# Decoder layer with routed experts: the threshold search on two exact numbers, candidates counted by VectorE and by ScalarE's sign sums

## The chip, the cores and the metric

The kernel runs on one core of a Trainium2 chip, as one program that is launched once. The time is device microseconds for the whole program. Engines are named TensorE (PE), VectorE (DVE), ScalarE (ACT), GpSimd (POOL) and SyncE (SP, which only issues DMAs here).

## What is computed

A decoder layer over 128 sequences of 64 tokens of 128 numbers (8192 tokens): self attention with 16 heads and a time bias, cross attention over a context of the same shape, and a layer of 8 experts. Only the choice of the experts' tokens matters here:

```python
cap = max(1, T // E)                      # 8192 // 8 = 1024
xt = x.reshape(T, D)
logits = xt @ Wg
probs = jax.nn.softmax(logits, axis=-1)
pT = probs.T
_, top_idx = jax.lax.top_k(pT, cap)
sel = jnp.zeros((E, T), dtype=bool).at[jnp.arange(E)[:, None], top_idx].set(True)
...
for e in range(E):
    gate = jnp.where(tok2exp == e, weights, 0.0)
    h = jax.nn.gelu(xt @ W1[e], approximate=False) @ W2[e]
    out = out + gate[:, None] * h
```

Each expert takes the 1024 tokens with its largest probabilities. To know them the kernel needs, for each expert, the 1024th largest of 8192 probabilities, exactly; ties at that value are settled by the tokens' order.

## The kernel before

The program has three parts, one after the other: self attention, cross attention and `routing_and_experts`. The first two run in a software pipeline over 16 units of 8 sequences and are not touched. Their last product is `lg`, the logits of all tokens, with 128 tokens on the partitions and 64 tiles of tokens times 8 experts along a row.

`routing_and_experts` then runs in stages that follow each other:

1. Softmax: VectorE and ScalarE make the probabilities `pr`. Eight DMAs on SyncE's queue spread them into `prx`: each expert has 16 partitions, each of them 512 columns, so that a partition holds 512 probabilities of one expert. Behind them the same queue asks for the experts' weights.
2. The threshold search. A probability as a float32 between 0 and 1 has 30 bits that count, and for positive floats the order of the bit patterns is the order of the numbers. The search fixes two bits of the threshold in each of 15 rounds, from the top. In a round there are three candidates: the bits so far with 01, 10 and 11 added (`candx`). For each the kernel counts how many columns of a partition reach it; a matmul with `sameh`, which is 1 where two partitions belong to one expert, adds the 16 partitions' counts; the largest candidate that at least 1024 probabilities reach is the new threshold (`thrx`).
3. A chain of small operations, mostly on VectorE, from the copy of the threshold (`thr_rows`) to `slots`, the place of each token among the sorted ones.
4. GpSimd scatters 64 tiles of tokens into `sorted_rows` in memory, in an order set by `slots`.
5. 71 tiles of sorted rows are loaded, go through their expert's two matmuls, and are scattered into the output.

Each engine has one program in written order, and semaphores join them; nothing is rearranged. In a round before, VectorE writes the candidates (L1247), counts candidates 1 and 2 over 512 columns (L1251, L1253) and the third over 256 (L1255); GpSimd compares the other 256 columns with the third (L1113), and ScalarE adds up those hits (L1198, a copy with a sum). TensorE adds over the partitions (L1138, and L1139 for ScalarE's part). VectorE compares with 1024 (L1259), picks the candidates that passed (L1260) and takes the largest (L1261). `then(...)` lets VectorE wait for its own instruction before it goes on:

```python
then(nc.vector.tensor_scalar(flagx[:, :], ps_c[:, 0, 0:3], float(CAP), None, ALU.is_ge))
then(nc.vector.copy_predicated(reached[:, :], flagx[:, :], candx[:, :]))
then(nc.vector.tensor_reduce(thrx[:, :], reached[:, :], AX.X, ALU.max))
```

An instruction with `accum_out` also leaves the sum over its row; in the trace it is followed by a short instruction on the same engine that reads the accumulator (DVE_READ_ACCUMULATOR, ACTIVATION_READ_ACCUMULATOR).

Of the kernel before, what the change touches and what calls it, by code (L numbers as in the profile page):

```python
# [33 lines left out]
SHARE = CAP // 4  # L34
# [969 lines left out]

def routing_and_experts(nc, a, m, out):


    with ExitStack() as stack:
# [32 lines left out]
        prx = s.sb("prx", [P, CAP // 2])  # L1041
        hitx = s.sb("hitx", [P, CAP // 2])
        hitp, hita = (s.sb(n, [P, CAP // 2 - SHARE]) for n in ("hitp", "hita"))
        thrx = s.sb("thrx", [P, 1])
        candx, reached = (s.sb(n, [P, 3]) for n in ("candx", "reached"))
        cntx = s.sb("cntx", [P, 4], F16)
        sameh = s.sb("sameh", [P, P], F16)
        flagx = s.sb("flagx", [P, 3], I32)
        levels = s.sb("levels", [P, 3 * ROUNDS], I32)
        thr_rows = s.sb("thr_rows", [P, P])  # L1050
        cands_ready, third_found, third_counted = (s.sem(n) for n in ("cands_ready", "third_found", "third_counted"))
# [36 lines left out]

        @block.sync
        def _(sp):  # L1090
# [3 lines left out]
            sp.dma_start(levels[:, :], a["threshold_levels"].partition_broadcast(P)).then_inc(tables, 16)  # L1094
# [14 lines left out]
        def _(pool):  # L1109
            pool.wait_ge(probs_moved, 16 * E)  # L1110
# [78 lines left out]
        def _(act):  # L1189
            act.wait_ge(shifted_logits, 1)  # L1190
            nc.scalar.activation(lg[:, :, :], lg[:, :, :], ACT.Exp).then_inc(exp_ready, 1)

            for i in range(ROUNDS):
                act.wait_ge(third_found, i + 1)
                if i:
                    act.wait_ge(third_counted, i)
                with nc.allow_low_precision(reason=EXACT):
                    nc.scalar.activation(hita[:, :], hitp[:, :], ACT.Copy, accum_out=cntx[:, 3:4]).then_inc(third_counted, 1)  # L1198

            act.wait_ge(third_counted, ROUNDS)  # L1200
            nc.scalar.activation(hita[:, 0:1], hitp[:, 0:1], ACT.Gelu)
# [12 lines left out]
        def _(dve):  # L1214
# [20 lines left out]
            then(nc.vector.memset(thrx[:, :], 0.0))  # L1235

# [6 lines left out]
            then(nc.vector.tensor_copy(sameh[:, :], same[:, :]))  # L1243
            nc.vector.tensor_copy(m.rows[:, :, :, INDEX].rearrange("p u q -> p (u q)").bitcast(I32), index[:, :]).then_inc(rows_done, 1)
            dve.wait_ge(probs_moved, 16 * E)
            for i in range(ROUNDS):
                nc.vector.tensor_tensor(candx[:, :].bitcast(I32), levels[:, 3 * i:3 * i + 3], thrx[:, :].bitcast(I32).broadcast_to([P, 3]),  # L1247
                                        ALU.bitwise_or).then_inc(cands_ready, 1)
                dve.wait_ge(cands_ready, i + 1)
                with nc.allow_low_precision(reason=EXACT):  # L1250
                    then(nc.vector.tensor_scalar(hitx[:, :], prx[:, :], candx[:, 0:1], None, ALU.is_ge, ALU.add, accum_out=cntx[:, 0:1]))  # L1251
                with nc.allow_low_precision(reason=EXACT):
                    then(nc.vector.tensor_scalar(hitx[:, :], prx[:, :], candx[:, 1:2], None, ALU.is_ge, ALU.add, accum_out=cntx[:, 1:2]))  # L1253
                with nc.allow_low_precision(reason=EXACT):
# [198 lines left out]
```

## Time and profile before

| | |
|---|---|
| median of three runs | 1029.75 us (1028.71 to 1030.11) |
| the profiled execution's own time | 1030.21 us |
| its span, first to last instruction | 1028.4 us |
| busy: TensorE, VectorE, ScalarE, GpSimd | 77%, 69%, 46%, 41% of the span |
| chain that ended last, largest shares by line | GpSimd L1121 (scatter into `sorted_rows`) 6%; TensorE L1177 2%, L1171 2%; VectorE's counts L1253 1%, L1251 1%, L1255 1% |
| threshold search, first candidates to `thr_rows` | 762.68 to 811.21 us |

The shares of busy time are means over the whole span, and most of it is attention. What the search costs is read from its own stretch. The chain that ended last is given there in shares of the whole span; the search has many short lines in it.

### The profile page before, as it was taken

Reading aid. Unit: us, or ns where it says so; the run is one execution under the profiler, and the core shown is the slowest. Engines: PE = TensorE matmul, PEld = TensorE weight load, DVE = VectorE, ACT = ScalarE, POOL = GpSimd, SP = SyncE. Lnnn points to the kernel's source line nnn. Section 1 sums busy time; section 2 is a strip of 40 time slices with the busy share of each in tenths; the row PEclk is TensorE's granted clock in tenths of the full one; section 3 lists DMA queues with packets and bytes.
Section 4 is the critical chain, followed back from the end, with each engine's and each line's share of the span. In section 5 each row is a group of like instructions: output and inputs, shape, how many; then the busy total and the mean of one; then the engine's idle time right before and its main releaser. Section 6 shows DMA issues by size and latency. Waiting matters only on the chain. (4 is left out here: it accounts for less than half of the span.)

```text
span 1028.4 us, 20846 instructions
## 1 busy us (share of the span) xinstructions
PE 790.5 (77%) x6660; PEld 595.7 (58%) x6692; DVE 706.6 (69%) x1596; ACT 469.7 (46%) x896; POOL 420.9 (41%) x660
## 2 busy tenths in 40 slices
PE   4999999999999767999999999999510000019994
PEld 2677667666767545777777777777410000009884
DVE  4788788888878555788888888877358850007773
ACT  3655565556555324665666666675211100004441
POOL 5321231122120255555555444532212137756775
PEclk9999999999999968999999999999755555559997
DMA  4800000000000364000001000000020001123331
GB/s 133 199 22 11 10 10 20 10 10 20 1 1 1 62 95 80 22 12 22 21 20 41 20 20 20 10 1 2 1 98 0 0 21 53 53 68 86 103 101 41
DMA packets 49575, 39.17 MB, mean 38 GB/s; under 512 B 7779, under 2 KB 42981, under 8 KB 49265
## 3 DMA queue, kind: packets, MB, share of 16 engines
q1 hardware_dynamic: 44912, 29.83, 12.1%
q0 software_dynamic: 4320, 8.53, 2.5%
q8 instruction: 29, 0.48, 0.2%
q10 hardware_dynamic: 288, 0.13, 0.1%
q14 instruction: 26, 0.20, 0.1%
HBM read 20.69 MB, written 13.78 MB: 34 GB/s over the span
## 5 line engine op out<-in xcount | busy, mean ns | idle before, releaser
L899 DVE TENSOR_REDUCE self_mx<-self_sc 128x16 f32<-128x1024 f32 x64 | 78.4, 1225 | 31.6 <-PE self_sc L497 31.1
L373 POOL TENSOR_SCALAR kx<-self_kt,gmask,bkg 128x512 f32<-128x512 f32 x32 | 24.4, 772 | 173.6 <-ACT self_kt L742 173.6
L1166 PE MATMUL bank<-consts,e_xn 128*128 128x128 f32 x71 | 20.7, 292 | 93.9 <-DVE e_xn L1333 93.9
L790 ACT ACTIVATE cross_pts<-cross_pt 128x512 f32<-128x512 f32 x128 | 69.1, 590 | 48.8 <-PE cross_pt L512 48.7
L790 ACT ACTIVATE self_pts<-self_pt 128x512 f32<-128x512 f32 x128 | 69.0, 591 | 42.7 <-PE self_pt L512 42.3
L1333 DVE TENSOR_SCALAR e_xn<-row 128x128 f32<-128x128 f32 x71 | 26.0, 367 | 87.3 <-DMA row<-sorted_rows 86.7
L899 DVE TENSOR_REDUCE cross_mx<-cross_sc 128x16 f32<-128x1024 f32 x64 | 78.4, 1225 | 9.6 <-PE cross_sc L497 5.5
L1126 POOL DMA_INDIRECT out_dram<-orow,row x71 | 70.0, 986 | 32.2 <-DVE orow L1340 17.9
L906 DVE TENSOR_TENSOR self_sh<-self_sc,self_mx 128x1024 f32<-128x1024 f32 x64 | 78.4, 1225 | 6.9
L906 DVE TENSOR_TENSOR cross_sh<-cross_sc,cross_mx 128x1024 f32<-128x1024 f32 x64 | 78.2, 1223 | 4.7
L1121 POOL DMA_INDIRECT sorted_rows<-rows,slots x64 | 62.0, 969 | 47.4 <-DVE slots L1320 28.2
L1206 ACT ACTIVATE e_xt<-bank 128x128 f32<-128x128 f32 x71 | 19.7, 278 | 114.9 <-PE bank L1166 114.9
L512 PE MATMUL cross_pt<-consts,cross_sh 128*128 128x128 f32 x512 | 68.0, 276 | 4.5 <-DVE cross_c L927 3.1
L512 PEld LDWEIGHTS cross_pt<-consts,cross_sh 128*128 128x128 f32 x512 | 57.9, 142 | 22.6 <-issue 22.2
L547 PE MATMUL cross_pv<-cross_pts,vb 128*36 128x128 f32 x1024 | 69.0, 277 | 0.0
L547 PE MATMUL self_pv<-self_pts,vb 128*36 128x128 f32 x1024 | 68.5, 276 | 0.1
L512 PE MATMUL self_pt<-consts,self_sh 128*128 128x128 f32 x512 | 67.1, 274 | 1.8 <-DVE ctx L927 1.4
L512 PEld LDWEIGHTS self_pt<-consts,self_sh 128*128 128x128 f32 x512 | 57.4, 140 | 16.8 <-issue 16.7
L497 PE MATMUL cross_sc<-kx,qx 64*128 64x256 f32 x512 | 66.6, 380 | 0.0
L497 PE MATMUL self_sc<-kx,qx 64*128 64x256 f32 x512 | 66.6, 380 | 0.0
L1166 PEld LDWEIGHTS bank<-consts,e_xn 128*128 128x128 f32 x71 | 10.2, 144 | 96.7 <-issue 92.9
L727 ACT ACTIVATE qx<-cross_job,bqs 32x512 f32<-32x512 f32 x62 | 42.2, 681 | 52.2 <-PE cross_job L572 51.0
(232 smaller groups left out, 1959.5 us busy)
## 6 DMA issues: line engine op xcount, KB each, us to landing
sorted_rows<-pad SPq DMA_DIRECT2D x1, 4686.0 KB, 23.0
row<-sorted_rows SPq DMA_DIRECT2D x71, 66.0 KB, 1.9
self_xin<-x_tiles_dram SPq DMA_DIRECT2D x16, 256.0 KB, 2.8
cross_xin<-x_rows_dram SPq DMA_DIRECT2D x16, 256.0 KB, 2.8
ctxt<-ctx SPq DMA_DIRECT2D x62, 64.0 KB, 2.4
cross_ct<-ctx_turned_dram SPq DMA_DIRECT2D x11, 256.0 KB, 2.5
w<-w_dram SPq DMA_DIRECT2D x2, 1024.0 KB, 6.2
early<-ctx_turned_dram SPq DMA_DIRECT2D x5, 256.0 KB, 7.2
```

Of the source, the lines that this page charges most:

```text
L373: nc.gpsimd.tensor_scalar(m.kx[:, fu, :, g, :], keys_of(f).rearrange("p (b k) -> p b k", b=UB), m.gmask[:, g:g + 1], m.bkg[:, n_att, g:g + ...
L497: last = nc.tensor.matmul(sc[c % 2][:, jj, :, b, :], m.qx[r, u, 2 * c + b, :, :], m.kx[r, u, 2 * c + b, :, :], start=False, stop=(b == 1))
L512: last = nc.tensor.transpose(pt[:, jj, g, :], sh[:, c % 2, G * jj + g, :], m.ident[:, :])
L547: last = nc.tensor.matmul(pv[64 * jj:64 * jj + 4 * OW, g, :], m.vb[:, u, c, 2 * g + jj, :, :, :].rearrange("p b c w -> p (b c w)"), pts[:, ...
L727: nc.scalar.activation(m.qx[r, fu, :, c % 2, :], job[r, :].rearrange("p (b q) -> p b q", b=UB), ACT.Identity, bias=m.bqs[r, n_att:n_att + ...
L790: nc.scalar.activation(pts[:, c % 2, jj, :, :], pt[:, jj, :, :], ACT.Exp).then_inc(exp_ready, 1)
L899: nc.vector.tensor_reduce(mx[:, c % 2, :], scores_of(c), AX.X, ALU.max).then_inc(max_ready, 1)
L906: nc.vector.tensor_tensor(sh[:, c % 2, :, :].rearrange("p h (b k) -> p (h b) k", b=2), scores_of(c), mx[:, c % 2, :].unsqueeze(2).broadcas ...
L1121: nc.gpsimd.indirect_dma_start(m.sorted, bass.IndirectOffsetOnAxis(ap=slots[:, t:t + 1], axis=0), m.rows[:, t // UT, t % UT, :], None).the ...
L1126: nc.gpsimd.indirect_dma_start(out, bass.IndirectOffsetOnAxis(ap=row[:, c, INDEX:ROW].bitcast(I32), axis=0), orow[:, c, :], None, bounds_c ...
L1166: nc.tensor.transpose(px[n % 2], xn[:, n % 2, :], m.ident[:, :]).then_inc(xt_ready, 1)
L1333: nc.vector.tensor_scalar(xn[:, n % 2, :], row[:, c, 0:D], row[:, c, MEAN:MEAN + 1], row[:, c, RSTD:RSTD + 1], ALU.subtract, ALU.mult).the ...
```

## The change

The 30 bits of a probability are split into two numbers that a float32 holds exactly: `high`, the upper 16 bits (as a whole number, with 14 zeros below), and `low`, the lower 14. VectorE masks and converts for `high`, masks for `low`; GpSimd converts `low`. Eight rounds search `high`. Then `both = (high - threshold) + low`, and seven rounds search that for the lower bits. The candidates are now ordinary sums: a step times the number of candidates that passed, plus a base. The tables hold each candidate lowered by half a unit, so that no number equals one.

The counting is divided anew. VectorE counts candidate 1 over 512 columns and candidate 2 over the first 256. ScalarE takes the other 256 columns of candidate 2 and all 512 of candidate 3, as sums of the sign of (candidate - number). A sum of signs s over n columns means (n - s) / 2 numbers above, so TensorE adds three products: constants (`sameh` with `fullx`), VectorE's counts (`sameh`), and the sign sums with `halfh`, which is -0.5 times `sameh`. GpSimd no longer counts.

After the matmuls VectorE compares the three totals with 1024 and sums the result in the same instruction (`jump`: 0 to 3 passed). One more instruction makes the next candidates: `jump` times the step, plus a base that GpSimd has prepared one round ahead. GpSimd keeps the running threshold in `thrx` and adds the next table row to it (`basex`). Where the digit changes, after the eighth round, and at the end, VectorE waits for GpSimd's threshold. `then` waits between VectorE's counts are gone.

```diff
         @block.gpsimd
+            pool.wait_ge(prepared, 6)
+            nc.gpsimd.tensor_copy(low[:, :], lowi[:, :]).then_inc(prepared, 1)
             for i in range(ROUNDS):
-                pool.wait_ge(cands_ready, i + 1)
-                nc.gpsimd.tensor_scalar(hitp[:, :], prx[:, SHARE:], candx[:, 2:3], None, ALU.is_ge).then_inc(third_found, 1)
+                pool.wait_ge(jumped, i + 1)
+                so_far = None if starts_digit(i) else thrx[:, i:i + 1]
+                nc.gpsimd.tensor_scalar(thrx[:, i + 1:i + 2], jump[:, i % 2:i % 2 + 1], digit_step(i), so_far, ALU.mult,
+                                        *(() if so_far is None else (ALU.add,))).then_inc(bases_found, 1)
+                pool.wait_ge(bases_found, bases_at(i))
+                if needs_base(i):
+                    nc.gpsimd.tensor_scalar(basex[:, (i + 1) % 2, :], levels[:, i + 2, :], thrx[:, i + 1:i + 2], None, ALU.add).then_inc(bases_found, 1)
...
         @block.tensor
...
             def count(i):
+                if i:
+                    pe.wait_ge(jumped, i)
+                nc.tensor.matmul(ps_c[:, 0, 0:3], sameh[:, :], fullx[:, :], start=True, stop=False)
                 pe.wait_ge(counts_ready, i + 1)
-                pe.wait_ge(third_counted, i + 1)
-                nc.tensor.matmul(ps_c[:, 0, 0:3], sameh[:, :], cntx[:, 0:3], start=True, stop=False)
-                nc.tensor.matmul(ps_c[:, 0, 2:3], sameh[:, :], cntx[:, 3:4], start=False, stop=True).then_inc(counted, 1)
+                nc.tensor.matmul(ps_c[:, 0, 0:2], sameh[:, :], cntx[:, 0:2], start=False, stop=False)
+                pe.wait_ge(signs_counted, i + 1)
+                nc.tensor.matmul(ps_c[:, 0, 1:3], halfh[:, :], cntx[:, 2:4], start=False, stop=True).then_inc(counted, 1)
...
         @block.scalar
...
+            act.wait_ge(tables, 16 * 4)
+            nc.scalar.activation(hita[:, -2:-1], levels[:, 0, 0:1], ACT.Sign)
             for i in range(ROUNDS):
-                act.wait_ge(third_found, i + 1)
-                if i:
-                    act.wait_ge(third_counted, i)
+                act.wait_ge(cands_ready, i + 1)
                 with nc.allow_low_precision(reason=EXACT):
-                    nc.scalar.activation(hita[:, :], hitp[:, :], ACT.Copy, accum_out=cntx[:, 3:4]).then_inc(third_counted, 1)
+                    nc.scalar.activation(hita[:, COLUMNS:COLUMNS + COLUMNS // 2], searched(i)[:, COLUMNS // 2:], ACT.Sign, bias=candidates(i)[:, 1:2], scale=-1.0,
+                                         accum_out=cntx[:, 2:3])
+                with nc.allow_low_precision(reason=EXACT):
+                    nc.scalar.activation(hita[:, 0:COLUMNS], searched(i), ACT.Sign, bias=candidates(i)[:, 2:3], scale=-1.0, accum_out=cntx[:, 3:4])\
+                        .then_inc(signs_counted, 1)
...
         @block.vector
...
+            then(nc.vector.tensor_scalar(digits[:, :], prx[:, :].bitcast(I32), HIGH_MASK, None, ALU.bitwise_and))
+            nc.vector.tensor_copy(high[:, :], digits[:, :]).then_inc(cands_ready, 1)
+            nc.vector.tensor_scalar(lowi[:, :], prx[:, :].bitcast(I32), LOW_MASK, None, ALU.bitwise_and).then_inc(prepared, 1)
             for i in range(ROUNDS):
...
+                    nc.vector.tensor_scalar(hitx[:, 0:COLUMNS], searched(i), candidates(i)[:, 0:1], None, ALU.is_ge, ALU.add, accum_out=cntx[:, 0:1])
...
+                    nc.vector.tensor_scalar(hitx[:, COLUMNS:COLUMNS + COLUMNS // 2], searched(i)[:, 0:COLUMNS // 2], candidates(i)[:, 1:2], None, ALU.is_ge, ALU.add,
+                                            accum_out=cntx[:, 1:2]).then_inc(counts_ready, 1)
                 dve.wait_ge(counted, i + 1)
+                nc.vector.tensor_scalar(passed[:, :], ps_c[:, 0, 0:3], float(CAP), None, ALU.is_ge, ALU.add, accum_out=jump[:, i % 2:i % 2 + 1])\
+                    .then_inc(jumped, 1)
+                if i + 1 == HIGH_ROUNDS:
+                    dve.wait_ge(prepared, 7)
+                    dve.wait_ge(bases_found, bases_at(HIGH_ROUNDS - 1))
+                    nc.vector.scalar_tensor_tensor(out=both[:, :], in0=high[:, :], scalar=thrx[:, i + 1:i + 2], in1=low[:, :],
+                                                   op0=ALU.subtract, op1=ALU.add).then_inc(cands_ready, 1)
+                elif i + 1 < ROUNDS:
+                    dve.wait_ge(jumped, i + 1)
...
+                        dve.wait_ge(bases_found, bases_at(i - 1) + 1)
+                        level = basex[:, i % 2, :]
+                    nc.vector.scalar_tensor_tensor(out=candx[:, (i + 1) % 2, :], in0=jump[:, i % 2:i % 2 + 1].broadcast_to([P, 3]), scalar=digit_step(i),
+                                                   in1=level, op0=ALU.mult, op1=ALU.add).then_inc(cands_ready, 1)
+            dve.wait_ge(bases_found, bases_at(ROUNDS - 1))
+            then(nc.vector.tensor_copy(thri[:, :], thrx[:, HIGH_ROUNDS:ROUNDS + 1:ROUNDS - HIGH_ROUNDS]))
+            then(nc.vector.tensor_tensor(thr_bits[:, :], thri[:, 0:1], thri[:, 1:2], ALU.bitwise_or))
```

The functions that give a round its numbers: `digit_step(i)` is the worth of the round's lowest bit, `starts_digit(i)` is true for i = 0 and i = 8 (rounds are counted from 0 in the code), whose candidates come straight from the table `levels`, `searched(i)` is `high` in the first eight rounds and `both` afterwards.

VectorE's program in one round before, from the candidates to the maximum, stood so (a bracket names the semaphores an instruction waits for; `step` is VectorE's own):

```order
L1247 TENSOR_TENSOR candx<-levels,thrx 128x3 [waits step]
L1251 TENSOR_SCALAR hitx,cntx<-prx,candx 128x512 [waits cands_ready]
L1253 TENSOR_SCALAR hitx,cntx<-prx,candx 128x512 [waits step]
L1255 TENSOR_SCALAR hitx,cntx<-prx,candx 128x256 [waits step]
L1257 COPY reached<-thrx 128x3
L1259 TENSOR_SCALAR flagx<-bank0 128x3 [waits counted,step]
L1260 COPY_PREDICATED reached<-flagx,candx 128x3 [waits step]
L1261 TENSOR_REDUCE thrx<-reached 128x1 [waits step]
```

After the change VectorE's program at the start of the search, from the arrival of the probabilities to the candidates of the third round, is this:

```order
L1297 TENSOR_SCALAR digits<-prx 128x512 [waits probs_moved]
L1298 CAST high<-digits 128x512 [waits step]
L1299 TENSOR_SCALAR lowi<-prx 128x512
L1303 TENSOR_SCALAR hitx,cntx<-high,levels 128x512 [waits cands_ready]
L1305 TENSOR_SCALAR hitx,cntx<-high,levels 128x256
L1308 TENSOR_SCALAR passed,jump<-bank0 128x3 [waits counted]
L1321 SCALAR_TENSOR_TENSOR candx<-jump,levels 128x3 [waits jumped]
L1303 TENSOR_SCALAR hitx,cntx<-high,candx 128x512 [waits cands_ready]
L1305 TENSOR_SCALAR hitx,cntx<-high,candx 128x256
L1308 TENSOR_SCALAR passed,jump<-bank0 128x3 [waits counted]
L1321 SCALAR_TENSOR_TENSOR candx<-jump,basex 128x3 [waits bases_found,jumped]
```

Eight instructions of a round have become four, three preparing ones stand ahead of the first count, and `high` releases ScalarE before the third of them.

Where the digit changes, VectorE's program after the change runs from the comparison of the eighth round into the first counts on `both`:

```order
L1308 TENSOR_SCALAR passed,jump<-bank0 128x3 [waits counted]
L1313 SCALAR_TENSOR_TENSOR both<-high,thrx,low 128x512 [waits bases_found,prepared]
L1303 TENSOR_SCALAR hitx,cntx<-both,levels 128x512 [waits cands_ready]
L1305 TENSOR_SCALAR hitx,cntx<-both,levels 128x256
L1308 TENSOR_SCALAR passed,jump<-bank0 128x3 [waits counted]
```

In place of small candidates there is one operation over 512 columns, and it waits for GpSimd's threshold (`bases_found`).

GpSimd's program after the change, at the start of the search:

```order
L1148 CAST low<-lowi 128x512 [waits prepared,probs_moved,tables]
L1152 TENSOR_SCALAR thrx<-jump 128x1 [waits jumped]
L1156 TENSOR_SCALAR basex<-levels,thrx 128x3 [waits bases_found]
L1152 TENSOR_SCALAR thrx<-jump,thrx 128x1 [waits jumped]
L1156 TENSOR_SCALAR basex<-levels,thrx 128x3 [waits bases_found]
```

One comparison of 256 columns in each round has become two operations of one and three columns, which wait for VectorE's comparison and not for the candidates.

## Rows read from the trace of the kernel before

**Rows 1.** Stages: time, busy us (instructions) by engine, granted clock, DMA.
```profile
core 0: us, PE busy (x) PEld busy (x) DVE busy (x) ACT busy (x) POOL busy (x), PEclk, DMA share, GB/s
762.00:812.00 50.00, 3.63 (x31) 2.14 (x31) 41.07 (x166) 9.20 (x32) 13.85 (x15) 0.50 0.11 42
...
837.00:925.00 88.00, 2.36 (x7) 1.64 (x8) 3.12 (x8) 1.10 (x4) 62.02 (x64) 0.50 0.18 56
```

**Rows 2.** Timeline, third round: start, duration, engine, line, operation, [idle before <- releaser].
```profile
769.17 0.16 DVE L1247 TENSOR_TENSOR candx<-levels,thrx 128x3 int32<-128x3 int32 x1
769.37 0.75 DVE L1251 TENSOR_SCALAR_CACHE_REDUCE hitx<-prx,candx 128x512 f32<-128x512 f32 x1
769.43 0.92 POOL L1113 TENSOR_SCALAR hitp<-prx,candx 128x256 f32<-128x256 f32 x1 [2.31 <-DVE candx L1247]
770.04 0.09 DVE L1251 DVE_READ_ACCUMULATOR hitx<-prx,candx 128x1 f16 x1
770.16 0.75 DVE L1253 TENSOR_SCALAR_CACHE_REDUCE hitx<-prx,candx 128x512 f32<-128x512 f32 x1
770.38 0.42 ACT L1198 ACTIVATE hita<-hitp 128x256 f32<-128x256 f32 x1 [2.72 <-POOL hitp L1113]
770.71 0.19 ACT L1198 ACTIVATION_READ_ACCUMULATOR hita<-hitp 128x1 f16 x1
...
770.96 0.48 DVE L1255 TENSOR_SCALAR_CACHE_REDUCE hitx<-prx,candx 128x256 f32<-128x256 f32 x1
771.36 0.08 DVE L1255 DVE_READ_ACCUMULATOR hitx<-prx,candx 128x1 f16 x1
...
771.50 0.19 PE L1138 MATMUL bank<-cntx,sameh 128*128 128x3 f16 x1 [3.02 <-DVE hitx L1255]
...
771.55 0.17 PE L1139 MATMUL bank<-cntx,sameh 128*128 128x1 f16 x1
771.82 0.16 DVE L1259 TENSOR_SCALAR flagx<-bank 128x3 int32<-128x3 f32 x1 [0.30 <-PE bank L1139]
...
772.41 0.16 DVE L1247 TENSOR_TENSOR candx<-levels,thrx 128x3 int32<-128x3 int32 x1
```

**Rows 3.** Timeline, ends of the search and start of the scatter.
```profile
762.68 0.16 DVE L1247 TENSOR_TENSOR candx<-levels,thrx 128x3 int32<-128x3 int32 x1 [3.28 <-DMA prx<-pr]
...
809.72 1.28 ACT L1201 ACT_TABLE_LOAD   x1
...
811.21 0.23 DVE L1262 COPY thr_rows<-thrx 128x128 f32<-128x128 f32 x1
...
837.35 1.48 POOL L1121 DMA_INDIRECT sorted_rows<-rows,slots  x1 [28.20 <-DVE slots L1320]
```

**Rows 4.** ScalarE's groups, shapes apart: busy us, mean ns, idle before and releasers.
```profile
L790 ACT ACTIVATE cross_pts<-cross_pt 128x512 f32<-128x512 f32 x128 | 69.1, 590 | 48.8 <-PE cross_pt L512 48.7
...
L727 ACT ACTIVATE qx<-cross_job,bqs 32x512 f32<-32x512 f32 x62 | 42.2, 681 | 52.2 <-PE cross_job L572 51.0
...
L1198 ACT ACTIVATION_READ_ACCUMULATOR hita<-hitp 128x1 f16 x15 | 2.9, 191 | 0.0
...
L1191 ACT ACTIVATE lg<-lg 128x512 f32<-128x512 f32 x1 | 0.6, 631 | 3.9 <-DVE lg L1228 3.9
```

**Rows 5.** VectorE's groups, shapes apart.
```profile
L1287 DVE TENSOR_TENSOR rank<-rank,want 128x512 f32<-128x512 f32 x1 | 0.7, 693 | 0.0
...
L1302 DVE CAST hotb<-hot 128x512 bf16<-128x512 f32 x1 | 0.4, 428 | 0.0
...
L1243 DVE CAST sameh<-same 128x128 f16<-128x128 f32 x1 | 0.2, 227 | 0.0
```

**Rows 6.** GpSimd's groups of small operations.
```profile
L360 POOL TENSOR_TENSOR cross_rstd<-cross_veps,minus_half 128x4 f32<-128x4 f32 x31 | 32.2, 1038 | 3.9 <-POOL cross_negmean L358 0.2
...
L357 POOL TENSOR_SCALAR cross_veps<-cross_moments 128x4 f32<-128x4 f32 x31 | 7.3, 236 | 135.1 <-DVE cross_moments L836 120.9 <-issue 9.5 <-POOL rows L426 4.7
```

**Rows 7.** Timeline, GpSimd and VectorE at the program's start.
```profile
8.83 2.02 POOL L126 MEMSET vb<- 128x2304 f32 x1
8.88 2.05 DVE L160 CAST dupb<-consts 128x128 bf16<-128x128 f32 x1
```

More of the change, by code:

```diff
@@ L33 @@
 ROUNDS = BITS // 2
-SHARE = CAP // 4
+HIGH_ROUNDS = 8
+LOW_BITS = BITS - 2 * HIGH_ROUNDS
+LOW_MASK = (1 << LOW_BITS) - 1
+HIGH_MASK = (1 << BITS) - 1 - LOW_MASK
+COLUMNS = CAP // 2
 PAIRS = B // 2
@@ L1002, with digit_step, starts_digit @@
 EXACT = "counts to 512, which float16 holds exactly"
+def digit_step(i):
+    return float(1 << LOW_BITS + 2 * (HIGH_ROUNDS - 1 - i)) if i < HIGH_ROUNDS else float(1 << 2 * (ROUNDS - 1 - i))
+def starts_digit(i):
+    return i in (0, HIGH_ROUNDS)
 def routing_and_experts(nc, a, m, out):
@@ L1087, in routing_and_experts, with needs_base, bases_at, searched @@
         block = stack.enter_context(nc.Block())
+        def needs_base(i):
+            return i + 2 < ROUNDS and not starts_digit(i + 1) and not starts_digit(i + 2)
+        def bases_at(i):
+            return i + 1 + len([j for j in range(i) if needs_base(j)])
+        def searched(i):
+            return (high if i < HIGH_ROUNDS else both)[:, :]
+        def candidates(i):
+            return levels[:, i, :] if starts_digit(i) else candx[:, i % 2, :]
         @block.sync
@@ L1232, in _ @@
             nc.vector.tensor_tensor(pr[:, :, :].rearrange("p e t -> p t e"), lg[:, :, :], wide(red[:, :]), ALU.mult).then_inc(probs_done, 1)
-            then(nc.vector.memset(thrx[:, :], 0.0))
             for ones_but_first in (carry, carryu, carryt):
@@ L1242, in _ @@
             dve.wait_ge(tables, 16 * 4)
-            then(nc.vector.tensor_copy(sameh[:, :], same[:, :]))
+            nc.vector.tensor_copy(sameh[:, :], same[:, :]).then_inc(prepared, 1)
+            nc.vector.tensor_scalar(halfh[:, :], same[:, :], -0.5, None, ALU.mult).then_inc(prepared, 1)
+            for k, full in enumerate((0, COLUMNS // 4, COLUMNS // 2)):
+                nc.vector.memset(fullx[:, k:k + 1], float(full)).then_inc(prepared, 1)
             nc.vector.tensor_copy(m.rows[:, :, :, INDEX].rearrange("p u q -> p (u q)").bitcast(I32), index[:, :]).then_inc(rows_done, 1)
@@ L1254, in _ @@
-                with nc.allow_low_precision(reason=EXACT):
-                    nc.vector.tensor_scalar(hitx[:, 0:SHARE], prx[:, 0:SHARE], candx[:, 2:3], None, ALU.is_ge, ALU.add, accum_out=cntx[:, 2:3])\
-                        .then_inc(counts_ready, 1)
-                then(nc.vector.tensor_copy(reached[:, :], thrx[:, :].broadcast_to([P, 3])))
-                dve.wait_ge(counted, i + 1)
-                then(nc.vector.tensor_scalar(flagx[:, :], ps_c[:, 0, 0:3], float(CAP), None, ALU.is_ge))
@@ L1425 @@
         "token_index": token_index,
-        "threshold_levels": np.array([v << (BITS - 2 - 2 * i) for i in range(ROUNDS) for v in (1, 2, 3)], np.int32),
+        "threshold_levels": np.array([v * digit_step(i) - (0.5 if i >= HIGH_ROUNDS else 0.5 * (1 << LOW_BITS))
+                                      for i in range(ROUNDS) for v in (1, 2, 3)], np.float32),
         "time_tile": np.concatenate([rows, rows]),
```

41 lines of the change are left out of this document (22 added, 19 removed).

## The prediction

> **What bounds the kernel now.** I read three views, in this order. The table of stages first: from 762 to 812 us, the threshold search, VectorE works 41.07 of 50 us, GpSimd 13.85, ScalarE 9.20, TensorE 3.63, and TensorE's granted clock is 0.50 (1.2 GHz) [rows 1]. In the stage from 837 on GpSimd works almost alone (62.02 of 88 us). So no other stage runs beside the search: the scatter needs the slots, the slots need the thresholds, and the experts need the scattered rows. What the search gains, the span gains. Second the timeline of one round [rows 2]. It is one chain: candidates at 769.17, three counts on VectorE one after the other, two matmuls at 771.50 and 771.55, the comparison at 771.82, two more small operations, the next candidates at 772.41. That is 3.24 us. GpSimd and ScalarE count a piece of the third candidate inside it and are done at 770.90, half a microsecond before VectorE, so they end nothing. Third the ends of the search: from the first candidates at 762.68 to the copy of the threshold at 811.21 [rows 3] it takes 48.53 us, 15 rounds of 3.235.
>
> **What a round costs afterwards.** I count from the moment the candidates stand.
>
> VectorE's branch. One count of 512 columns advances the engine by 0.79 us (769.37 to 770.16), one of 256 by 0.48 (770.96 to the end of its read at 771.44) [rows 2]. After the change it makes one of each instead of two and one. With 0.04 to start (candidates end at 769.33, the count starts at 769.37) that is 0.04 + 0.79 + 0.48 = 1.31. From there the rows give 0.06 to the first matmul, 0.05 to the second and 0.27 to the comparison: 1.31 + 0.38 = 1.69 to the comparison.
>
> ScalarE's branch is new on the chain: a sign sum of 256 columns and one of 512, in SBUF, with a bias that is a column of numbers. No such instruction is in the trace, so I build it. 256 columns took 0.42, 512 in SBUF 631 ns (the exponential) [rows 2, 4]. The bias column costs the difference between 681 and 590 ns, 0.09 [rows 4]. The read of the accumulator takes 191 ns and began 0.09 before its instruction's end (770.71 against 770.80) [rows 2, 4]. So the small one takes 0.51 - 0.09 + 0.19 = 0.61, the large one 0.72 - 0.09 + 0.19 = 0.82. If the second doesn't overlap the first one's read the sum is 1.43, if it overlaps as the read does, 1.34; nothing in the trace puts two accumulating instructions back to back on ScalarE, so I take the middle, 1.39. Starting after another engine's signal took 0.03 (ScalarE behind GpSimd, 770.35 to 770.38) to 0.10 (GpSimd behind VectorE, 769.33 to 769.43); I take 0.05. The matmul over the signs is the last in the group, so behind it come 0.06 + 0.27. That makes 0.05 + 1.39 + 0.33 = 1.77 to the comparison. It is 0.08 later than VectorE's branch: **ScalarE sets the round**, narrowly. The first matmul, over the constants, needs only the comparison before it, so it lies under the counts.
>
> The comparison with its sum. A counting instruction grows by (0.75 - 0.48) / 256 = 1.05 ns a column [rows 2]; at three columns it takes 0.21, its read begins 0.08 before its end (770.04 against 770.12) and lasts 0.09: 0.22 in all. Then 0.04 and 0.16 for the next candidates, one small instruction like the old one at 769.17. Old: 0.59 from comparison to candidates plus 0.16 (771.82, 772.41); new: 0.22 + 0.04 + 0.16 = 0.42.
>
> A round is therefore 1.77 + 0.42 = 2.19 us against 3.24; with VectorE's branch last it would be 1.69 + 0.42 = 2.11.
>
> GpSimd updates the threshold and the next base behind each comparison. Two small operations at about 236 ns [rows 6] and 0.10 to start are done 0.6 after it, and the base is due a whole round later, 2.2 us. Even at 1038 ns each, the dearest small row of GpSimd [rows 6], they need 0.10 + 2.1 = 2.2 and just about fit. So they are hidden inside the rounds by the counts, and on the path only where the digit changes and at the end.
>
> **The sum, from 762.68 on.** Preparation: masking, converting, masking again, each over 512 columns, before VectorE's first count. The nearest row is a conversion of 512 columns, 428 ns; the dearest is 693, a two-input operation [rows 5]. One input with a constant is nearer to the conversion: 3 x 0.46 = 1.38 with the gaps; the bound is 3 x 0.72 = 2.16. The first candidates come ready from a table. Round 0 then ends in its comparison at 1.38 + 0.79 + 0.48 + 0.38 = 3.03 (ScalarE starts before the third preparing instruction and is not late here). Seven rounds of 2.19 bring the eighth comparison to 18.36. There the digit changes: 0.10 + 0.24 + 0.05 for GpSimd's threshold and 0.69 for an operation over 512 columns with two inputs replace 0.20 of candidates, so this round costs 2.19 + 0.88 and ends at 21.43. Six more: 34.57. The end: 0.22 for the comparison, 0.39 for GpSimd again, two small VectorE instructions at 0.20: 35.58. GpSimd at 1038 ns would add 0.8 at the border and 0.8 here. The conversion of the low digits on GpSimd has seven rounds of cover, its only follower in a hurry being the base of round 2, due at 5 us. ScalarE's table of functions for the sign, 1.28 [rows 3], is fetched while the engine waits for the probabilities; the one for Gelu comes after the last sign instead of under the last round, with the 26 us of slots (811.21 to 837.35) and the 88 us of scatter as cover [rows 1, 3].
>
> 48.53 - 35.58 = **12.95 us saved**. The profiled execution took 1030.21 (span 1028.4), 0.46 above the median of the three runs, so 1017.3 for it and 1029.75 - 12.95 = **1016.8** for the median.
>
> **The rivals.**
>
> *VectorE sets the round.* If ScalarE's two sums overlap fully and it starts at 0.03, its branch is 1.70 and level with VectorE's 1.69. Rounds of 2.11 save 14 x 0.08 = 1.1 more: 1015.7. For it: the read did begin early in the one row there is. Against: the sign has a bias and the copy had none. 0.18.
>
> *GpSimd gets into VectorE's way.* In the trace a conversion of 128 x 128 on VectorE that started 0.05 after a memset on GpSimd lasted 2.05 us, until that memset ended [rows 7]; alone it takes 227 ns [rows 5]. Now each round has a GpSimd operation due at the same signal as the candidates. If it gets in first, the candidates wait up to its 0.24, in 13 rounds: 3.1, so 1019.9. Against: VectorE needs 0.04 after a signal and GpSimd 0.10, so the candidates should be first and GpSimd, which has time, waits. 0.20.
> The Trainium skill, "SBUF — State Buffer", section "Who interferes with whom", says that a VectorE instruction with two SBUF inputs excludes a GpSimd instruction that reads SBUF for its whole length, whichever came first; the candidates and GpSimd's threshold are such a pair. By that rule the time is decided by who starts first, 1016.8 or 1019.9; the trace agrees as far as one engine being held (2.05 us against 227 ns), for a memset and a conversion, not for this pair.
>
> *Slower: ScalarE reloads its table in every round.* A load is 1.28 us [rows 3] and stood before the first instruction of a new function. Were one made for every round's signs, ScalarE's branch would carry 15 x 1.28 = 19.2 more: 1036.0. It decides from 12.95 / 15 = 0.86 us of extra per round on. Against: the copies with sums in the old rounds had no load between them, and the new rounds hold one function only. 0.03.
>
> *The gain is lost behind the search.* Something else would have to end the wait for the scatter or the experts 12.95 us later than the slots: 1029.75. Behind the search come VectorE's chain of small operations and then GpSimd's scatter, which the slots release [rows 3], and the weights were asked for before the first round. 0.02.
>
> **How the numbers follow.** The forecast has 0.50, with its own range of 1015.8 to 1018.4 (ScalarE at 1.34 or 1.43 per round is 0.6 either way, the preparation up to 0.8, the three runs spread by 1.4). The rest, 0.07, is costs of the new instructions that no row bounds, 1021 to 1026. The range from 1014.5 (VectorE sets the round, less the spread) to 1021.0 (the GpSimd rival with the dear preparation) holds the first three cases, 0.88, less their tails. A change of 0.2%, 2.1 us, is about what a measurement here can tell from none. Faster 0.94, same 0.03 (the lost gain and a part of the rest), slower 0.03.
>
> **What the changed profile would show.** Rounds of 2.1 to 2.3 us, with the comparison released by the matmul behind ScalarE's second read, that read ending 0.1 or so after VectorE's; no table load between two sign sums; candidates 0.04 after the comparison's read and 0.16 long; one long gap where the digit changes, 3.1 us from comparison to comparison. The same distance as before from the copy of the threshold to the first scatter, 811.21 to 837.35 [rows 3]. I'm wrong if ScalarE's branch is over 1.6 us, if the candidates last 0.3 or more because GpSimd holds them, or if the preparation takes over 2.2.

## The result, and the profile after

The changed kernel takes 1014.87 us (median of four runs, 1012.52 to 1016.38) against 1029.3 for the kernel before beside it: a ratio of 0.9853 [0.984, 0.9866], 14.4 us less. The forecast was 1016.8, 12.95 less; its own narrow range, 1015.8 to 1018.4, is missed by 0.9 at the lower end; the wide one, 1014.5 to 1021.0, holds by 0.4. The profiled execution took 1016.38 (span 1014.6).

Over the whole span TensorE is busy 79%, VectorE 68%, ScalarE 47% and GpSimd 41%, each within two points of before. The table of stages, cut like [rows 1] (columns as there), shows the change: in the search VectorE works 24.33 of 33 us where it worked 41.07 of 50, and ScalarE 21.10 where it worked 9.20. GpSimd's scatter keeps its stage (61.58 of 88 us, before 62.02).

```profile
764.00:797.00 33.00, 7.56 (x44) 4.51 (x44) 24.33 (x110) 21.10 (x62) 7.78 (x27) 0.50 0.17 64
797.00:823.00 26.00, 2.50 (x7) 0.95 (x7) 22.06 (x42) 0.04 (x1) 0.00 (x0) 0.50 0.00 0
823.00:911.00 88.00, 2.38 (x7) 1.66 (x8) 2.65 (x7) 1.11 (x4) 61.58 (x64) 0.50 0.18 56
```

Then the timeline of the changed kernel: the first sign, the preparation and the first comparison, the third round (beside [rows 2]), the change of digit, the end, and the first two scatters (beside [rows 3]).

```profile
757.56 0.20 ACT L1241 ACTIVATE hita<-levels 128x1 f32<-128x1 f32 x1 [2.36 <-DMA levels<-threshold_levels_dram]
...
764.21 0.43 DVE L1297 TENSOR_SCALAR digits<-prx 128x512 int32<-128x512 int32 x1 [3.33 <-DMA prx<-pr]
764.67 0.43 DVE L1298 CAST high<-digits 128x512 f32<-128x512 int32 x1
765.01 0.42 DVE L1299 TENSOR_SCALAR lowi<-prx 128x512 int32<-128x512 int32 x1
...
765.34 0.74 DVE L1303 TENSOR_SCALAR_CACHE_REDUCE hitx<-high,levels 128x512 f32<-128x512 f32 x1
...
766.80 0.16 DVE L1308 TENSOR_SCALAR_CACHE_REDUCE passed<-bank 128x3 f32<-128x3 f32 x1 [0.31 <-PE bank L1185]
...
769.00 0.17 DVE L1321 SCALAR_TENSOR_TENSOR candx<-jump,basex 128x3 f32<-128x3 f32 x1
769.07 0.26 POOL L1152 TENSOR_SCALAR thrx<-jump,thrx 128x1 f32<-128x1 f32 x1 [1.36 <-DVE passed L1308]
769.20 0.51 ACT L1245 ACTIVATE hita<-high,candx 128x256 f32<-128x256 f32 x1 [0.68 <-DVE candx L1321]
769.20 0.74 DVE L1303 TENSOR_SCALAR_CACHE_REDUCE hitx<-high,candx 128x512 f32<-128x512 f32 x1
769.61 0.19 ACT L1245 ACTIVATION_READ_ACCUMULATOR hita<-high,candx 128x1 f16 x1
769.71 0.71 ACT L1248 ACTIVATE hita<-high,candx 128x512 f32<-128x512 f32 x1
769.87 0.47 DVE L1305 TENSOR_SCALAR_CACHE_REDUCE hitx<-high,candx 128x256 f32<-128x256 f32 x1
770.27 0.09 DVE L1305 DVE_READ_ACCUMULATOR hitx<-high,candx 128x1 f16 x1
770.32 0.19 ACT L1248 ACTIVATION_READ_ACCUMULATOR hita<-high,candx 128x1 f16 x1
770.57 0.19 PE L1185 MATMUL bank<-cntx,halfh 128*128 128x2 f16 x1
770.79 0.16 DVE L1308 TENSOR_SCALAR_CACHE_REDUCE passed<-bank 128x3 f32<-128x3 f32 x1 [0.43 <-PE bank L1185]
770.99 0.16 DVE L1321 SCALAR_TENSOR_TENSOR candx<-jump,basex 128x3 f32<-128x3 f32 x1
771.19 0.51 ACT L1245 ACTIVATE hita<-high,candx 128x256 f32<-128x256 f32 x1 [0.68 <-DVE candx L1321]
...
780.75 0.16 DVE L1308 TENSOR_SCALAR_CACHE_REDUCE passed<-bank 128x3 f32<-128x3 f32 x1 [0.43 <-PE bank L1185]
781.48 0.75 DVE L1313 SCALAR_TENSOR_TENSOR both<-high,thrx,low 128x512 f32<-128x512 f32 x1 [0.56 <-POOL thrx L1152]
783.86 0.16 DVE L1308 TENSOR_SCALAR_CACHE_REDUCE passed<-bank 128x3 f32<-128x3 f32 x1 [0.43 <-PE bank L1185]
...
795.54 1.28 ACT L1251 ACT_TABLE_LOAD   x1
...
795.81 0.16 DVE L1308 TENSOR_SCALAR_CACHE_REDUCE passed<-bank 128x3 f32<-128x3 f32 x1 [0.44 <-PE bank L1185]
796.84 0.23 DVE L1326 COPY thr_rows<-thr_bits 128x128 f32<-128x128 f32 x1
...
822.48 0.20 DVE L1384 CAST slots<-red 128x64 int32<-128x64 f32 x1
822.58 0.74 DVE L1387 TENSOR_TENSOR past<-tau,ends 128x568 f32<-128x568 f32 x1
823.57 1.25 POOL L1164 DMA_INDIRECT sorted_rows<-rows,slots  x1 [27.16 <-DVE slots L1384]
825.12 0.97 POOL L1164 DMA_INDIRECT sorted_rows<-rows,slots  x1 [0.30 <-issue]
```

The reader is to see four things. A round, from sign sum to sign sum, is 769.20 to 771.19, 1.99 us, where it was 3.235. ScalarE's second read ends at 770.51, VectorE's at 770.36, and the matmul over the signs follows at 770.57: ScalarE ends the round. (Only in the first round, where VectorE has the third preparing instruction ahead of its counts, VectorE's read ends later: 766.50 against 766.44.) The whole search is 764.21 to 796.84, 32.63 us, against 48.53 [rows 3]: 15.90 less. And the first scatter starts 0.89 after the slots are written (822.68 to 823.57).

In the kernel before it was 0.30: to the first scatter in [rows 3] belong these two rows of its timeline, the slots ahead of it and the second scatter behind.

```profile
836.85 0.20 DVE L1320 CAST slots<-red 128x64 int32<-128x64 f32 x1
...
839.12 0.96 POOL L1121 DMA_INDIRECT sorted_rows<-rows,slots  x1 [0.30 <-issue]
```

The two spans differ by 13.8 us, and the stages say where: -15.90 in the search; +0.59 from `thr_rows` to the first scatter (26.73 against 26.14); -0.02 behind that scatter's start (191.03 against 191.05); +1.53 ahead of the search, which began at 764.21 instead of 762.68. The last one isn't the change's. In the traces of the eleven runs with the untouched attention code the search began anywhere from 761.2 to 764.2, and the same kernel profiled again began it at 761.69. The -0.02 is no fixed number either: from the first scatter's start to the end the twelve traces take 189.8 to 193.2 us. The search is therefore compared in its own stretch below.

### The profile page after: what moved, and what is told of

It is laid out like the page before. It is cut to its first block and busy times, and to the rows that moved or that the text cites. A ratio compares the mean times of both kernels' runs of the same rounds, so it can differ in the third digit from the quotient of the medians.

```text
span 1014.6 us, 20871 instructions
## 1 busy us (share of the span) xinstructions
PE 797.2 (79%) x6707; PEld 599.4 (59%) x6707; DVE 690.0 (68%) x1543; ACT 480.8 (47%) x927; POOL 413.3 (41%) x672
```

## The experiments

The theory after the result: the gain is the search's own, it adds up from three parts (waits, counting, update), ScalarE ends each round but the first, and the 0.59 at the scatter has a separate cause. Rivals are named where they are tested. Each time is a median, each ratio is against the kernel before on the same chip. The columns round and search are read from each run's trace: from comparison to comparison, and from VectorE's first instruction behind the probabilities to `thr_rows`.

| kernel | us | ratio | round | search |
|---|---|---|---|---|
| wait put back (e1) | 1015.23 | 0.9854 [0.9833, 0.9875] | 1.99 | 32.76 |
| more signs (e2) | 1017.22 | 0.9883 [0.9866, 0.9899] | 2.20 | 35.70 |
| counting alone (e3) | 1021.16 | 0.992 [0.9903, 0.9936] | 2.44 | 36.66 |
| before, waits out (e4) | 1026.66 | 0.997 [0.9961, 0.998] | 2.98 | 44.78 |
| fewer signs (e5) | 1012.37 | 0.9835 [0.9819, 0.9852] | 1.93 | 31.91 |
| update alone (e6) | 1021.52 | 0.9923 [0.9906, 0.994] | 2.51 | 40.59 |
| `past` later (e7) | 1015.02 | 0.9864 [0.9847, 0.988] | 1.99 | 32.60 |
| last wait out (e8) | 1013.26 | 0.9845 [0.9828, 0.9861] | 1.99 | 32.59 |
| together (e9) | 1013.19 | 0.9835 [0.9822, 0.9849] | 1.93 | 31.62 |
| changed kernel again (e10) | 1014.05 | 0.9839 [0.9826, 0.9853] | 1.99 | 32.63 |

**Who ends the round.** In the changed kernel VectorE gets back its wait between its two counts, which makes its branch longer and leaves ScalarE's as it is.

```diff
-nc.vector.tensor_scalar(hitx[:, 0:COLUMNS], searched(i), candidates(i)[:, 0:1], ..., accum_out=cntx[:, 0:1])
+then(nc.vector.tensor_scalar(hitx[:, 0:COLUMNS], searched(i), candidates(i)[:, 0:1], ..., accum_out=cntx[:, 0:1]))
```

> The changed kernel with one wait put back: VectorE again waits for its first count before it starts the second. Theory (ScalarE's sign sums end the round, VectorE's counts are done 0.15 us earlier): the second count starts 0.79 instead of 0.67 us after the first, VectorE's branch ends 0.03 before ScalarE's, rounds of 1.99 to 2.03 us, total within 0.6 us of the changed kernel. Rival (VectorE's counts end the round, and the gain beyond the forecast is the missing wait): rounds of 2.11 us, 1.8 us slower.

The timeline of that kernel, third round:

```profile
767.96 0.75 DVE L1303 TENSOR_SCALAR_CACHE_REDUCE hitx<-high,candx 128x512 f32<-128x512 f32 x1
768.75 0.48 DVE L1305 TENSOR_SCALAR_CACHE_REDUCE hitx<-high,candx 128x256 f32<-128x256 f32 x1
769.08 0.19 ACT L1248 ACTIVATION_READ_ACCUMULATOR hita<-high,candx 128x1 f16 x1
769.16 0.08 DVE L1305 DVE_READ_ACCUMULATOR hitx<-high,candx 128x1 f16 x1
```

The second count starts 0.79 behind the first instead of 0.67, VectorE ends at 769.24, ScalarE at 769.27, and the round stays at 1.99. ScalarE sets the round, and VectorE had 0.15 to spare. The 0.13 that the whole search grew by (32.76) lies in the first round, the one that VectorE ends. The other direction: ScalarE counts candidate 2 whole and VectorE only candidate 1.

```diff
-nc.scalar.activation(hita[:, COLUMNS:COLUMNS + COLUMNS // 2], searched(i)[:, COLUMNS // 2:], ACT.Sign, ...)
+nc.scalar.activation(hita[:, COLUMNS:2 * COLUMNS], searched(i), ACT.Sign, ...)
...
-nc.vector.tensor_scalar(hitx[:, COLUMNS:COLUMNS + COLUMNS // 2], searched(i)[:, 0:COLUMNS // 2], candidates(i)[:, 1:2], ...)
...
```

> The changed kernel with candidate 2 counted by ScalarE alone over all 512 columns; VectorE keeps candidate 1 only. Theory (ScalarE ends the round): its two sums grow by 256 columns at 0.83 ns, 0.21 us, so rounds of 2.20 us and 3.1 us more in total. Rival (VectorE ends the round): VectorE's branch falls by 0.47 us, ScalarE's old slack takes part of the growth, rounds of 2.05 us or less.

The first sign sums of two rounds that follow each other:

```profile
768.69 0.72 ACT L1245 ACTIVATE hita<-high,candx 128x512 f32<-128x512 f32 x1 [0.68 <-DVE candx L1318]
...
770.89 0.72 ACT L1245 ACTIVATE hita<-high,candx 128x512 f32<-128x512 f32 x1 [0.68 <-DVE candx L1318]
```

The round takes 2.20, and the search 3.07 more. The 256 columns more cost 0.21, just what ScalarE's instruction grew by (0.51 to 0.72); the 0.47 taken off VectorE gave nothing back.

**Moving the border.** VectorE takes 320 (`BY_VECTOR`) of the 512 columns of candidate 2, ScalarE 192.

```diff
-searched(i)[:, COLUMNS // 2:], ACT.Sign
+searched(i)[:, BY_VECTOR:], ACT.Sign
...
-searched(i)[:, 0:COLUMNS // 2], candidates(i)[:, 1:2]
+searched(i)[:, 0:BY_VECTOR], candidates(i)[:, 1:2]
...
```

> The changed kernel with candidate 2 split 320 columns to VectorE and 192 to ScalarE instead of 256 and 256. Theory (ScalarE ends the round, VectorE has 0.15 us to spare): ScalarE's part falls by 64 x 0.83 ns = 0.05 us and VectorE's grows by 64 x 1.04 ns = 0.07, so both end together: rounds of 1.94 us, the search 31.9 us, 0.8 us less in total. Rival (VectorE's branch, with the matmul that must stand ahead of the other, already ends the round): rounds of 2.06 us, 1.0 us more.

```profile
770.29 0.19 ACT L1249 ACTIVATION_READ_ACCUMULATOR hita<-high,candx 128x1 f16 x1
770.36 0.09 DVE L1306 DVE_READ_ACCUMULATOR hitx<-high,candx 128x1 f16 x1
```

Its timeline shows both branches ending within 0.03 (770.48 and 770.45), and the round is 1.93. The search is 0.72 shorter, which is below what total times can tell: the intervals of this and the changed kernel overlap.

**The three parts.** Into the kernel before only the waits' removal: its counts write to separate columns of `hitx`, so that the first two need no `then`.

```diff
-then(nc.vector.tensor_scalar(hitx[:, :], prx[:, :], candx[:, 0:1], None, ALU.is_ge, ALU.add, accum_out=cntx[:, 0:1]))
+nc.vector.tensor_scalar(hitx[:, 0:CAP // 2], prx[:, :], candx[:, 0:1], None, ALU.is_ge, ALU.add, accum_out=cntx[:, 0:1])
...
```

> The kernel before with only the waits between VectorE's three counts taken out, each count writing its own columns. Theory (without a wait a count starts under the accumulator read of the one before, 0.67 instead of 0.79 us after it): rounds of 3.24 - 0.24 = 3.00 us, 3.6 us faster than before. Rival (the waits cost nothing, a count cannot start until the one before has ended): rounds of 3.23 us, total as before.

The timeline of one of its rounds:

```profile
770.40 0.75 DVE L1251 TENSOR_SCALAR_CACHE_REDUCE hitx<-prx,candx 128x512 f32<-128x512 f32 x1
771.07 0.09 DVE L1251 DVE_READ_ACCUMULATOR hitx<-prx,candx 128x1 f16 x1
771.07 0.74 DVE L1253 TENSOR_SCALAR_CACHE_REDUCE hitx<-prx,candx 128x512 f32<-128x512 f32 x1
```

Without the wait a count begins together with the read of the one before it, 0.67 after its start. Two such steps make 0.25 a round, 3.75 us over the search. It is the wait and not the shared columns: in e1 the columns are separate, and with the wait the distance is 0.79 again. Then the new counting with the old bits and the old update (a probability equal to candidate 3 counts half there, as do those of candidate 2 in ScalarE's columns):

```diff
-nc.gpsimd.tensor_scalar(hitp[:, :], prx[:, SHARE:], candx[:, 2:3], None, ALU.is_ge) ...
...
-nc.scalar.activation(hita[:, :], hitp[:, :], ACT.Copy, accum_out=cntx[:, 3:4]) ...
+nc.scalar.activation(hita[:, CAP // 2:3 * CAP // 4], prx[:, CAP // 4:], ACT.Sign, bias=candx[:, 1:2], scale=-1.0, accum_out=cntx[:, 2:3])
+nc.scalar.activation(hita[:, 0:CAP // 2], prx[:, :], ACT.Sign, bias=candx[:, 2:3], scale=-1.0, accum_out=cntx[:, 3:4]) ...
...
```

> The kernel before with the new division of the counting alone: VectorE counts candidate 1 and half of candidate 2, ScalarE the rest as sign sums, GpSimd none; the bits are not split and the threshold is updated by the old three instructions. A probability that equals a candidate counts half here. Theory (the counting and the update each give their share, and they add): the round is that of the changed kernel plus the longer update, 1.99 + 0.39 = 2.38 us, the search 35.7 us, 12.8 us under before and 3.1 above the changed kernel. Rival (the gain is mostly the shorter update): rounds of 2.8 us or more, at most 6.5 us under before.

```profile
769.04 0.19 PE L1141 MATMUL bank<-cntx,halfh 128*128 128x2 f16 x1
769.34 0.16 DVE L1264 TENSOR_SCALAR flagx<-bank 128x3 int32<-128x3 f32 x1 [0.42 <-PE bank L1141]
```

The round is 2.44. It is 0.06 over what was expected because the comparison there starts 0.30 after the last matmul's start, and the one in the changed kernel 0.22. The two differ in more than the sum: the one here also writes whole numbers and waits for a second semaphore, VectorE's own. Which of these costs the 0.08 isn't shown. The total fell by 8.5 us (1029.7 beside it to 1021.16), less than the 11.3 that the search and the way to the first scatter give: behind that scatter's start this trace is the longest of all, 193.21 against 191.05 before, and why isn't shown. Last the new numbers and update with VectorE counting 2.5 candidates:

```diff
-nc.scalar.activation(hita[:, COLUMNS:COLUMNS + COLUMNS // 2], searched(i)[:, COLUMNS // 2:], ACT.Sign, bias=candidates(i)[:, 1:2], ...)
-nc.scalar.activation(hita[:, 0:COLUMNS], searched(i), ACT.Sign, bias=candidates(i)[:, 2:3], ...)
+nc.scalar.activation(hita[:, 0:COLUMNS // 2], searched(i)[:, COLUMNS // 2:], ACT.Sign, bias=candidates(i)[:, 2:3], ...)
...
+nc.vector.tensor_scalar(hitx[:, COLUMNS:2 * COLUMNS], searched(i), candidates(i)[:, 1:2], ...)
...
```

> The changed kernel with the old division of the counting: VectorE counts candidates 1 and 2 over 512 columns and 3 over 256, ScalarE only the other 256 of candidate 3 as sign sums; the split of the bits, the sum of the comparison and the base of GpSimd stay. Theory (counting and update add): 2.985 of the old rounds without waits less 0.455 for the update, or 0.04 + 0.67 + 0.67 + 0.49 for VectorE's counts, 0.29 to the comparison and 0.36 to the candidates: rounds of 2.52 us, the search 40.6 us, 8 us more than the changed kernel. Rival (the short update pays only together with ScalarE's counting): rounds of 2.75 us or more, 11 us more.

The ledger of a round, from comparison to comparison: 3.23, less 0.25 for the waits (2.98), less 0.54 for the counting (2.44), less 0.45 for the update (1.99). The other way round the update takes 0.47 (2.51) and the counting 0.52. So counting and update add up in either order within 0.02. The waits don't: in the changed kernel, where ScalarE ends the round, the wait put back costs the round nothing (e1). Their 0.25 was measured in the kernel before, where VectorE does most of the counting and ends the round.

**The late scatter.** Two causes were open. Theory P: the two-input operation `past` on VectorE (822.58 to 823.32) holds GpSimd's scatter back. Theory W: GpSimd's wait at the end of its loop, for its own last threshold, stands ahead of the scatter. In the written program the first scatter now waits for four semaphores (rows, fill, slots, bases), before for three. For P, `past` was made to wait until the first scatter has landed, by a semaphore that this scatter sets:

```diff
...
+dve.wait_ge(thr_back, 16)
 then(nc.vector.tensor_tensor(past[:, :, :], tau[:, :].unsqueeze(2), ...
```

> The changed kernel with VectorE's operation on the tile numbers, which stands right behind the slots, held until the first scatter has landed. The second scatter starts 2.64 us after the slots' start in the changed kernel and 2.27 in the one before. Theory P (GpSimd cannot read the slots while VectorE's two-input operation runs): the first scatter starts 0.3 us after the slots' end and the second 1.6 to 1.9 us after their start, 0.7 us or more gained. Theory W (the fourth semaphore that the first scatter waits for costs a further instruction behind the slots' signal): no change, 2.64.

```profile
820.37 0.20 DVE L1385 CAST slots<-red 128x64 int32<-128x64 f32 x1
821.47 1.25 POOL L1165 DMA_INDIRECT sorted_rows<-rows,slots  x1 [27.17 <-DVE slots L1385]
823.02 0.97 POOL L1165 DMA_INDIRECT sorted_rows<-rows,slots  x1 [0.30 <-issue]
824.08 0.75 DVE L1389 TENSOR_TENSOR past<-tau,ends 128x568 f32<-128x568 f32 x1 [3.51 <-DMA sorted_rows<-rows,slots]
824.30 1.36 POOL L1165 DMA_INDIRECT sorted_rows<-rows,slots  x1 [0.30 <-issue]
```

The first scatter starts 1.10 behind the start of `slots` with nothing on VectorE, as it did with `past` there (1.09). P falls. What `past` does show is in the last two lines: the scatter that runs beside it takes 1.36, where the third scatter of the changed kernel takes 0.95. For W the wait is left out in the last round:

```diff
-pool.wait_ge(bases_found, bases_at(i))
+if i + 1 < ROUNDS:
+    pool.wait_ge(bases_found, bases_at(i))
```

> The changed kernel without GpSimd's wait for its own last threshold, so that the first scatter waits for three semaphores, as before, instead of four. Theory W (the fourth semaphore costs 0.37 us): the first scatter starts 0.50 and the second 2.27 us after the slots' start, as in the kernel before. Theory P (a conflict with VectorE): 1.09 and 2.64 as in the changed kernel. Total within the spread of the changed kernel either way.

```profile
820.47 0.20 DVE L1385 CAST slots<-red 128x64 int32<-128x64 f32 x1
820.98 1.47 POOL L1165 DMA_INDIRECT sorted_rows<-rows,slots  x1 [26.59 <-DVE slots L1385]
822.75 0.97 POOL L1165 DMA_INDIRECT sorted_rows<-rows,slots  x1 [0.30 <-issue]
```

The first scatter is back at 0.51 behind the start of `slots`, the second at 2.28, where it was 2.27 before (836.85 to 839.12) and 2.64 in the changed kernel. W holds: a fourth wait that had been met 26 us earlier costs 0.58 at the first scatter, of which 0.37 is left at the second. The rest comes back because the late first scatter no longer runs beside `past`: it takes 1.25 in the changed kernel and in e7, and 1.47 here and 1.48 in the kernel before, where it starts under `past`. Counting alone, which also has four waits there, shows 2.64, and the kernel before without waits, with three, 2.27. Why a wait that is long met costs time isn't shown.

**Together.** The border of e5, the wait of e8, the thresholds at the change of digit and at the end computed on VectorE (GpSimd's loop leaves the eighth and the last round out), and the mask for `low` moved from the preparation to the first round's gap.

```diff
-for i in range(ROUNDS):
+for i in filter(by_pool, range(ROUNDS)):
...
+then(nc.vector.scalar_tensor_tensor(out=thrx[:, i + 1:i + 2], in0=jump[:, i % 2:i % 2 + 1], scalar=digit_step(i), ...
```

> The changed kernel with what the runs point to: candidate 2 split 320 to 192; the low bits masked under the first counts' matmul; the threshold where the digit changes and at the end found by one small VectorE instruction instead of by GpSimd; GpSimd's wait for its last threshold gone, so the first scatter waits for three semaphores. Theory: rounds of 1.93 us; 0.1 us less before the first comparison; 0.36 instead of 0.74 us from the comparison's start to the operation on both digits, and as much less at the end; search 32.63 - 0.7 - 0.1 - 0.8 = 31.0 us; 0.37 off the first scatter; 2.0 us less in total than the changed kernel. Rival (the small instruction on VectorE waits as long for GpSimd's earlier threshold as before): search 31.8 us, 1.2 us less in total.

> The changed kernel once more, beside the combined one on the same chip. By the stages of its trace: search 32.6 us, 15.9 less than before, 0.4 given back at the first scatter, so 15.5 us or 1.5% faster than before. If instead the total of the first comparison, 14.4 us, is the right one, another stage of the program gives back 1 us, and the parts ahead of the search differ from those of the kernel before by that in every trace.

```profile
764.87 0.61 POOL L1153 CAST low<-lowi 128x512 f32<-128x512 int32 x1 [17.80 <-DVE lowi L1319]
764.88 0.62 DVE L1334 SCALAR_TENSOR_TENSOR candx<-jump,levels 128x3 f32<-128x3 f32 x1
...
778.68 0.16 DVE L1321 TENSOR_SCALAR_CACHE_REDUCE passed<-bank 128x3 f32<-128x3 f32 x1 [0.31 <-PE bank L1191]
779.13 0.75 DVE L1326 SCALAR_TENSOR_TENSOR both<-high,thrx,low 128x512 f32<-128x512 f32 x1
```

The change of digit (comparison to `both`) went from 0.73 to 0.45, the end from 1.03 to 0.79. But the timeline shows a new cost: GpSimd's conversion of `low`, which had lain under VectorE's counts, now starts 0.01 ahead of the first candidates, and these take 0.62 instead of 0.16. The search is 31.62, between the 31.0 hoped for and the changed kernel's 32.63; of the 0.62 missed, 0.46 are these candidates. It is nearer to the rival's 31.8, but not by the rival's cause: at the end the small VectorE instruction starts 0.20 after the comparison (793.25 and 793.05). In the total the two can't be told apart (0.9835 and 0.9839). So no version here is shown to beat the changed kernel by its total.

The changed kernel, timed again, repeats its search to 0.01 (32.63), and its median is 16.5 us under the kernel before (1030.52 less 1014.05). The intervals of the two timings overlap, and the 15.5 expected by stages lies in both.

## Why the prediction was right or wrong

The mechanism was right: the search is the path, what it gained reached the first scatter but for 0.59, ScalarE ends the rounds, GpSimd's updates lie under the counts (in the third round the next base is done at 769.73, and the candidates that need it start at 770.99), and no table is loaded inside the loop. The step that failed is the price of the terms, the round's above all: the search was to end after 35.58 and did after 32.63, and rounds of 2.1 to 2.3 were to be seen where 1.99 are. None of the three named signs of being wrong came up, since all three watch for times that come out longer. By the prediction's own terms:

- **A round after the change: 2.19 forecast, 1.99 measured; 13 of them are 2.57 of the 2.95 missed.** The sign sums were taken at 1.39, in the middle between overlapping and not; they take 1.31 (769.20 to 770.51), since the second starts 0.10 after the first one's read and the read itself ends 0.09 behind that. The Trainium skill, "ScalarE: Activation LUTs", section "What ACT_TABLE_LOAD costs", says that activations back to back overlap by about 93 ns; the trace shows that size between an activation and its own read (0.10) and between that read and the next activation (0.09), and none between the two activations, which stand end to end (the second starts at 769.71, where the first ends). From the read to the comparison it takes 0.28, not 0.33, and from the comparison to the next sums 0.40, not 0.47 with the start: the candidates start 0.20 behind the comparison's start, not 0.26.
- **Preparation: 1.38 forecast, 1.13 measured** (764.21 to 765.34). The three instructions last 0.42 to 0.43 as forecast, but the third begins 0.09 before the second ends. With VectorE's two counts, which end 0.12 sooner without the wait, and 0.30 instead of 0.38 from there to the comparison, the first comparison stands at 2.59 instead of 3.03.
- **VectorE's branch: 0.08 shorter than ScalarE's forecast, 0.15 measured.** The prediction priced its counts at 0.79, the distance with the `then` wait, though the change takes the wait away. It didn't matter for the round, but it made the rival in which VectorE sets the round look closer than it was. e4 measured the term, 0.67.
- **Change of digit 3.07 forecast, 3.11 measured; the end 1.01 and 1.03.** The end is right. That the change of digit agrees is luck: from the comparison to `both` it takes 0.73 instead of 0.61 and from `both` to the next sums 0.79 instead of 0.74 (`both` lasts 751 ns instead of 693, GpSimd's small operation 264 ns instead of 236), and the shorter way from the sums to the comparison, 1.59 instead of 1.72, takes it back.
- **Sign's table.** A load of 1.28 was assumed behind the waiting time. There is none: the first sign takes 0.20 at 757.56 with no load ahead of it, and the only load of this stretch is Gelu's, behind the last sign.
- **The way to the first scatter was to stay the same.** It grew by 0.59, through a wait that stands in the change and that the prediction put at nothing without a word.

Of the rivals, GpSimd in VectorE's way didn't come true in the changed kernel: candidates start 0.07 ahead of the threshold, and their eleven instructions behind a prepared base last 163 ns in the mean. The mechanism is real, as e9 shows where GpSimd starts first. The Trainium skill, "SBUF — State Buffer", section "Who interferes with whom", calls the port pair of these two engines an exclusive lock; the trace of e9 agrees for this pair of instructions, 0.62 against 0.16.

The sum's saving of 12.95 thus should have been 15.90 less the 0.4 to 0.6 at the scatter. What the medians gave, 14.4 here and 16.5 when the kernel was timed again, lies on both sides of that. The traces show two stretches that move by as much without the change, the start of the search and what lies behind the first scatter. That the first total came nearer to the forecast than the search did is therefore luck. So is the hit of the wide range: its lower end, 15.25 less than before, was set for rounds that VectorE ends, which didn't come about; the 15.3 by stages lies just outside it and the 16.5 well outside.

## What to carry to other kernels

In a chain of short instructions count start to start, and look up what a wait adds: when a change removes the wait, the row measured with it is too dear. Balance two engines that count in parallel by the ends of their last accumulator reads, since columns taken from the one that ends first bring nothing. Before moving a GpSimd operation out of the way, look at what VectorE does at its new place: beside one-input counts it was free, beside a two-input instruction it held the path until it ended (0.46).

## What was not expected of the hardware

- After a count of 512 columns VectorE's next count starts 0.67 behind its start when it doesn't wait for it, under that one's read, and 0.79 when it does. The plain instructions of the preparation show the same 0.12: `high`, which waits for `digits`, starts 0.46 behind its start, and `lowi`, which waits for nothing, 0.34 behind that of `high`, before `high` has ended.
- The comparison of three sums in PSUM (TensorE's result memory) starts 0.22 after the last matmul's start as `passed`, and 0.30 as `flagx` in e3. Whether that is the sum, the whole numbers or the second wait isn't shown.
- A fourth semaphore to wait for, though long met, put the first indirect scatter 0.58 later (1.09 against 0.51 behind the start of `slots`). The counting alone (e3), with another fourth semaphore, shows the same 1.10.
- An indirect scatter's issue on GpSimd lasted 1.36 beside a two-input operation on VectorE and 0.95 alone; the first one of its stage 1.47 and 1.25.
